# Graph attention and routed experts on one core: the last scatter, the zero rows and the preparation of the weights are put at other places

**Profile.** The page is one execution under the profiler, slowest core; times in us unless marked ns, Lnnn a source line. Parts: engine busy times, 40 slices in busy tenths (PEclk is TensorE's granted clock), DMA queues, the critical chain, the costliest instruction groups (busy, mean ns, idle before and its releaser), DMA issues.

```text
span 874.8 us, 19477 instructions
## 1 busy us (share of the span) xinstructions
PE 723.1 (83%) x4114; PEld 601.6 (69%) x4114; DVE 704.4 (81%) x2835; ACT 576.5 (66%) x1220; POOL 435.2 (50%) x447
## 2 busy tenths in 40 slices
PE   2887877787785460799999999999999999999990
PEld 1666766676675460588888888877888888888870
DVE  5689999999999890488888888877788878878870
ACT  2677767766775220577777777777777777777760
POOL 0004543453454613055655656666666657666663
PEclk9999999999997555799999999999999999999995
DMA  8612232421121286455674776788666556455320
GB/s 209 201 38 74 98 123 74 135 75 61 51 82 66 80 265 215 126 161 178 224 232 163 229 253 187 252 273 285 216 221 207 173 165 218 130 183 154 113 70 17
DMA packets 98785, 137.29 MB, mean 157 GB/s; under 512 B 11349, under 2 KB 79503, under 8 KB 98720
## 3 DMA queue, kind: packets, MB, share of 16 engines
q1 hardware_dynamic: 78944, 93.60, 34.6%
q0 software_dynamic: 18304, 42.39, 13.7%
q10 hardware_dynamic: 1472, 0.60, 0.3%
HBM read 53.19 MB, written 55.57 MB: 124 GB/s over the span
## 4 chain that ended last, share of the span: by engine, by line
PE 44%; issue 4%; SPq 4%; DMA 3%; POOL 3%; DVE 3%; ACT 1%; ACTq 0%; POOLq 0%; DVEq 0%
PE ps_l L1123 19%; PE ps_l L1135 18%; PE ps_x L1112 3%; PE ps_y L1144 3%; POOL out L1210 1%; SPq L1240 1%; DMA xs<-first_rows 1%; DVE hs L1192 1%; DMA second_rows<-xs 1%; SPq L1239 1%; POOL first_rows L111 1%; SPq L106 1%; DVE xs L1202 1%; DVE hs L1184 1%; DMA xs<-second_rows 1%
## 5 line engine op out<-in xcount | busy, mean ns | idle before, releaser
L1123 PE MATMUL ps_l<-xT,w1c 128*128 128x512 f32 x912 | 244.3, 403 | 2.1 <-DVE xT L1177 1.5
L111 POOL DMA_INDIRECT first_rows<-stage x128 | 126.3, 987 | 218.9 <-DVE stage L772 155.7
L1135 PE MATMUL ps_l<-hs,w2c 128*128 128x512 f32 x912 | 229.3, 400 | 0.0
L1192 DVE TENSOR_TENSOR hs<-hf,hs 128x512 fp32r<-128x512 f32 x304 | 211.0, 700 | 10.3 <-ACT hs L1164 2.2
L1216 POOL DMA_INDIRECT second_rows<-xs x152 | 152.7, 1005 | 121.2 <-DVE xs L1202 84.3
L1157 ACT ACTIVATE hf<-ps_l,bias 128x512 f32<-128x512 f32 x304 | 195.1, 689 | 21.8 <-DVE hs L1192 10.5
L1210 POOL DMA_INDIRECT out<-xs x152 | 154.2, 1015 | 87.8 <-DVE xs L1202 48.9
L1123 PEld LDWEIGHTS ps_l<-xT,w1c 128*128 128x128 f32 x912 | 166.9, 190 | 36.1 <-issue 2.9
L1135 PEld LDWEIGHTS ps_l<-hs,w2c 128*128 128x128 f32 x912 | 166.0, 189 | 32.6
L1184 DVE CAST hs<-hf 128x512 fp32r<-128x512 f32 x152 | 78.6, 517 | 76.7 <-ACT hf L1157 74.2
L1170 ACT ACTIVATE yT<-ps_l,bias 128x512 f32<-128x512 f32 x76 | 52.4, 690 | 99.9 <-PE ps_l L1135 99.9
(11 more groups left out here) (157 smaller groups left out, 999.2 us busy)
## 6 DMA issues: line engine op xcount, KB each, us to landing
xs<-first_rows SPq DMA_DIRECT2D x38, 520.0 KB, 4.0
xs<-second_rows SPq DMA_DIRECT2D x38, 516.0 KB, 3.9
w1c<-w1s SPq DMA_DIRECT2D x31, 512.0 KB
w2c<-w2s SPq DMA_DIRECT2D x31, 512.0 KB, 3.0
tok<-in_x SPq DMA_DIRECT2D x15, 512.0 KB, 5.0
first_rows<-zeros SPq DMA_DIRECT2D x8, 520.0 KB, 4.3
second_rows<-zeros SPq DMA_DIRECT2D x8, 516.0 KB, 5.7
second_rows<-xs POOLq DMA_INDIRECT x152
```

The lines of the kernel that those rows point to most:

```text
L111: nc.gpsimd.indirect_dma_start(out=firsts_dram, out_offset=bass.IndirectOffsetOnAxis(ap=stage[r][:, b, SLOT1:SLOT1 + 1].bitcast(I32), axis=0),
L1123: last = nc.tensor.matmul(ps_l1[c][:], w1c[r][:, a, c * P:(c + 1) * P], xT[r][:, b, :], start=(n == 0), stop=(n == 2))
L1135: last = nc.tensor.matmul(ps_l2[:], w2c[r][:, a, c * D:(c + 1) * D], hs[r][:, b, c, :], start=(c == 0 and n == 0), stop=(c == HC - 1 and n ...
L1192: nc.vector.tensor_tensor(hs[q % 2][:, 1, c, :], hf[c][:], hs[q % 2][:, 0, c, :].bitcast(F32), ALU.subtract).then_inc(low_ok, 1)
```

**Starting point.**

| what | value |
|---|---|
| time before | 881.99 us, median of 3 runs (879.57 to 884.93) |
| the profiled execution | 876.57 us, its span in the profile 874.8 us |
| TensorE busy | 723.1 us (83%) |
| VectorE busy | 704.4 us (81%) |
| ScalarE busy | 576.5 us (66%) |
| GpSimd busy | 435.2 us (50%) |
| window 100 to 180 us (octets) | of 80 us: VectorE 77.60, TensorE 61.89, ScalarE 57.41, GpSimd 37.64; granted TensorE clock 0.98 |
| window 325 to 350 us | of 25 us: VectorE 3.63, TensorE 0.00, ScalarE 1.49, GpSimd 7.68; granted clock 0.50 |
| window 450 to 650 us (tiles) | of 200 us: TensorE 197.83, VectorE 165.35, ScalarE 149.07, GpSimd 122.76; granted clock 1.00 |

**Computes.**

```python
# x: (128 graphs, 128 nodes, 128 features), adj: (128, 128)
x = x + gnn(layernorm(x), adj, W, a)
x = x + ffn(layernorm(x), Wr, br, ln_g, ln_b, W1, b1, W2, b2)

def gnn(h, adj, W, a):
    Wh = einsum('bnf,fo->bno', h, W)
    e = (Wh @ a[:128, 0])[:, :, None] + (Wh @ a[128:, 0])[:, None, :]
    e = where(e >= 0, e, 0.2 * e)
    e = where(adj == 0, -inf, e)
    return einsum('bij,bjo->bio', softmax(e), Wh)

def ffn(x, ...):                      # 16384 tokens, 8 experts, hidden 512, top 2
    logits = xt @ Wr + br
    top_p, top_idx = top_k(softmax(logits), 2)
    weights = top_p / top_p.sum(-1)
    xe = normalized(xt)[None] * ln_g[:, None] + ln_b[:, None]
    h = gelu(einsum('end,edh->enh', xe, W1) + b1[:, None])
    y = einsum('enh,ehd->end', h, W2) + b2[:, None]
    return sum over the two chosen experts of weight * y
```

**Modification.**

- GpSimd scatters the 16th octet in the graph layer's block too.
- The second buffer's zero rows behind each expert's rows are written by SyncE in the steps of tiles 1 to 5 of the next block, and SyncE waits for them at the step of tile NT1 - 3.
- The transposed vectors (columns) are made at the logits of octet 1, and the four bias products of expert e stand ahead of the logits of octet e + 2, in a part of the bank that holds the logits.
- GpSimd multiplies expert e's w1 by the layer norm's scale after the scatter of octet e + 2. ScalarE copies the high parts of w1 and w2 at the end of iteration e + 5. GpSimd subtracts them, for the remainders, after the scatter of octet e + 4. ScalarE's and VectorE's passes for this at the end of the block are gone.

```diff
         beyond = keep("beyond", [P, NT, CH], I32)
+        zeros = keep("zeros", [P, CH, R1])
+        tails = keep("tails", [1, 2, E], I32)
...
         scattered = [whole.enter_context(nc.semaphore(f"scattered{r}")) for r in range(NS)]
-        tails_zero = whole.enter_context(nc.semaphore("tails_zero"))
+        tails_zero = [whole.enter_context(nc.semaphore(f"tails_zero{l}")) for l in range(2)]
...
                          source[:, bass.ds(expert * width, width)]).then_inc(arrived[r], 16)
+
+        def zero_tail(sp, l, e):
+            rows, width = ((firsts_dram, R1), (seconds_dram, R2))[l]
+            base = (e - l) * CAP
+            row = sp.value_load(tails[0:1, l, e:e + 1], min_val=base, max_val=base + TOKENS)
+            sp.dma_start(rows[bass.ds(row, TILE), :].rearrange("(c p) r -> p c r", p=P),
+                         zeros[:, :, 0:width]).then_inc(tails_zero[l], 16)
...
         within = keep_to_route("within", [P, CH])
-        zeros = keep_to_route("zeros", [P, CH, R1])
         taken = keep_to_route("taken", [P, 2, E], BF16)
-        tails = keep_to_route("tails", [1, 2, E], I32)
...
             count_m = ps_m[:, 3 * OCT * E:3 * OCT * E + 2 * E]
+            cols_m = ps_m[:, 256:256 + NV]
+            b1_m = ps_m[:, 384:384 + E * HC]
...
             low1 = sem("low1")
+            scaled1 = sem("scaled1")
             high2 = sem("high2")
...
                         pe.wait_ge(rank_read, j)
+                    if h == 0 and j == WEIGHTS - 3:
+                        pe_columns(pe)
+                    if h == 0 and 0 <= j + 2 - WEIGHTS < E:
+                        pe_bias(pe, j + 2 - WEIGHTS)
                     for b in graphs(h):
...
                 yield True
+                if j == WEIGHTS - 3:
+                    dve_columns(dve)
+                    yield True
                 dve.wait_ge(lg_read, j + 1)
...
-            def pe_bias(pe):
-                pe.wait_ge(vecs_in, 64)
-                pe.wait_ge(u_read, 2 * NO)
-                nc.tensor.transpose(ps_u[0][:].rearrange("p b n -> p (b n)")[:, 0:NV], vecs[:],
-                                    ident[0:NV, 0:NV]).then_inc(cols_ps, 1)
+            def pe_counts(pe):
                 pe.wait_ge(all_taken, 1)
...
                                  stop=True).then_inc(count_ps, 1)
+
+            def pe_columns(pe):
+                pe.wait_ge(vecs_in, 64)
+                nc.tensor.transpose(cols_m, vecs[:], ident[0:NV, 0:NV]).then_inc(cols_ps, 1)
+
+            def pe_bias(pe, e):
                 pe.wait_ge(cols_ok, 1)
-                pe.wait_ge(wh_ok, 2 * NO)
-
-                for e in range(E):
-                    pe.wait_ge(raw1_in[e // 2], 16)
-                    for c in range(HC):
-                        mm = nc.tensor.matmul(ps_wh[:, 0, e * HC + c:e * HC + c + 1], raw1[:, e, c * P:(c + 1) * P],
-                                              cols[:, LB + e:LB + e + 1], start=True, stop=True)
-                    mm.then_inc(b1_ps, 1)
-
-            def act_weights2(act, experts):
-
-                for e in experts:
-                    act.wait_ge(raw2_in[e // 2], 32)
-                    nc.scalar.activation(w2s[:, e, 0, :], raw2[:, e, :], ACT.Copy).then_inc(high2, 1)
-
-            def act_weights1(act):
-
-                act.wait_ge(cols_ok, 1)
-                for e in range(E):
-                    act.wait_ge(raw1_in[e // 2], 16)
-
-                    nc.scalar.activation(w1s[:, e, 0, :], raw1[:, e, :], ACT.Copy,
-                                         scale=cols[:, LG + e:LG + e + 1]).then_inc(high1, 1)
+                pe.wait_ge(raw1_in[e // 2], 16)
+                for c in range(HC):
+                    mm = nc.tensor.matmul(b1_m[:, e * HC + c:e * HC + c + 1], raw1[:, e, c * P:(c + 1) * P],
+                                          cols[:, LB + e:LB + e + 1], start=True, stop=True)
+                mm.then_inc(b1_ps, 1)
+
+            def act_weights(act, e):
+                act.wait_ge(scaled1, e + 1)
+                nc.scalar.copy(w1s[:, e, 0, :], raw1[:, e, :]).then_inc(high1, 1)
+                act.wait_ge(raw2_in[e // 2], 32)
+                nc.scalar.copy(w2s[:, e, 0, :], raw2[:, e, :]).then_inc(high2, 1)
...
                 dve.wait_ge(cols_ps, 1)
-                nc.vector.tensor_copy(cols[:], ps_u[0][:].rearrange("p b n -> p (b n)")[:, 0:NV]).then_inc(cols_ok, 1)
+                nc.vector.tensor_copy(cols[:], cols_m).then_inc(cols_ok, 1)
                 dve.wait_ge(cols_ok, 1)
...
-            def dve_weights2(dve, experts):
-
-                for e in experts:
-                    dve.wait_ge(high2, e + 1)
-                    nc.vector.tensor_tensor(w2s[:, e, 1, :], raw2[:, e, :], w2s[:, e, 0, :].bitcast(F32),
-                                            ALU.subtract).then_inc(low2, 1)
-
-            def dve_weights1(dve):
-
-                for e in range(E):
-                    dve.wait_ge(high1, e + 1)
-                    dve.wait_ge(b1_ps, e + 1)
-                    nc.vector.scalar_tensor_tensor(w1s[:, e, 1, :], raw1[:, e, :], cols[:, LG + e:LG + e + 1],
-                                                   w1s[:, e, 0, :].bitcast(F32), ALU.mult,
-                                                   ALU.subtract).then_inc(low1, 1)
+            def dve_bias(dve):
                 dve.wait_ge(b1_ps, E)
-                nc.vector.tensor_tensor(bias[:, :, 0:HC],
-                                        ps_wh[:, 0, 0:E * HC].rearrange("p (e c) -> p e c", c=HC),
+                nc.vector.tensor_tensor(bias[:, :, 0:HC], b1_m.rearrange("p (e c) -> p e c", c=HC),
                                         cols[:, 0:B2].rearrange("p (e c) -> p e c", c=HC),
...
-            half_of_experts = (range(0, E // 2), range(E // 2, E))
-
-
+            def pool_scale(pool, e):
+                pool.wait_ge(b1_ps, e + 1)
+                nc.gpsimd.tensor_scalar(raw1[:, e, :], raw1[:, e, :], cols[:, LG + e:LG + e + 1], None,
+                                        ALU.mult).then_inc(scaled1, 1)
+
+            def pool_low(pool, e):
+                pool.wait_ge(high1, e + 1)
+                nc.gpsimd.tensor_tensor(w1s[:, e, 1, :], raw1[:, e, :], w1s[:, e, 0, :].bitcast(F32),
+                                        ALU.subtract).then_inc(low1, 1)
+                pool.wait_ge(high2, e + 1)
+                nc.gpsimd.tensor_tensor(w2s[:, e, 1, :], raw2[:, e, :], w2s[:, e, 0, :].bitcast(F32),
+                                        ALU.subtract).then_inc(low2, 1)
+
+            WEIGHTS = 4
...
                     act_norm2(act, i - 1)
-                if i in (NO - 1, NO):
-                    act_weights2(act, half_of_experts[i - NO + 1])
+                if 0 <= i - WEIGHTS - 1 < E:
+                    act_weights(act, i - WEIGHTS - 1)
...
                     dve_moments2(dve, i - 1)
-                if i in (NO, NO + 1):
-                    dve_weights2(dve, half_of_experts[i - NO])
                 streams = []
...
-                    for rows, width in ((firsts_dram, R1), (seconds_dram, R2)):
+                    for l, (rows, width) in enumerate(((firsts_dram, R1), (seconds_dram, R2))):
                         sp.dma_start(rows[NL * CAP:, :].rearrange("(c p) r -> p c r", p=P),
-                                     zeros[:, :, 0:width]).then_inc(tails_zero, 16)
+                                     zeros[:, :, 0:width]).then_inc(tails_zero[l], 16)
                     sp.wait_ge(tails_ok, 1)
-                    for l, rows, width in ((0, firsts_dram, R1), (1, seconds_dram, R2)):
-                        for e in range(l, NL + l):
-                            base = (e - l) * CAP
-                            row = sp.value_load(tails[0:1, l, e:e + 1], min_val=base, max_val=base + TOKENS)
-                            sp.dma_start(rows[bass.ds(row, TILE), :].rearrange("(c p) r -> p c r", p=P),
-                                         zeros[:, :, 0:width]).then_inc(tails_zero, 16)
+                    for n in range(NL):
+                        zero_tail(sp, 0, n)
...
                             load_weights(sp, e, t, w2c, w2all, 2 * HC * D, w2_in)
-                    sp.wait_ge(tails_zero, 16 * (2 * NL + 2))
+                    sp.wait_ge(tails_zero[0], 16 * (NL + 1))
...
                     iterations(lambda i, r: pe_iteration(pe, i, r))
-                    pe_bias(pe)
+                    pe_counts(pe)
...
                     iterations(lambda i, r: act_iteration(act, i, r))
-                    act_weights1(act)
...
                 def _(pool):
-                    for j in range(NO - 1):
+                    for j in range(NO):
                         pool_scatter(pool, j)
+                        if 0 <= j + 2 - WEIGHTS < E:
+                            pool_scale(pool, j + 2 - WEIGHTS)
+                        if 0 <= j - WEIGHTS < E:
+                            pool_low(pool, j - WEIGHTS)
...
                     dve.sem_inc(all_taken, 1)
-                    dve_columns(dve)
```

(9 more changed lines are left out.)

**Predicted.** Two stretches were to decide: SyncE's and GpSimd's path between octets and first tile, and VectorE's wait for logits in middle octets. About 25 us freed minus 13 us of cost gave 12 us gained: 870 us, range 859 to 881.

**Effect.** Run time went up by 1.8%.

The kernel got slower: 896.43 us (median of 4 runs, 894.66 to 898.46) against 880.78 us in the same sessions, a ratio of 1.0185 with a 95% interval of 1.0158 to 1.0211. The profiled execution took 898.46 us with a span of 896.6 us.

What follows compares the result with a forecast made beforehand.

Steps and rivals of the forecast that it cites:

- 13 us of new cost: Work returning in eight middle octets and beside the first tiles: 11 us for ScalarE and TensorE, 2 us for GpSimd and zero writes.
- What would be freed: Between octets and first tile, and near the octets' end: zero writes, scatter and VectorE's subtractions leave the path, about 25 us.
- its 12.1: Before the first load of rows: the last octet's scatter would run beside the planning, freeing 12.1 us.
- GpSimd's passes and the zero rows together: Pressure of GpSimd's 24 passes on VectorE, and zero writes beside the first tiles: 2 us added as an estimate.
- The ring of ScalarE and TensorE: Choice, norm, transpose, logits in eight middle octets: 2.0 us an octet, 16 us in all, counted at two thirds, 11 us.
- the full price: In eight middle octets, TensorE's four products at 0.9 us and ScalarE's two copies at 1.1 us each octet, 16 us.
- The zero rows beside the tiles: The second buffer's zero writes beside the first tiles: part of the 2 us estimate shared with GpSimd's passes.
- The strongest way to the other side: In the octets: full 16 us ring, plus 1.5 us an octet from GpSimd's passes, 12 us; near 885 us, slower.

**Why the prediction was wrong.**

The prediction gave 870 us, by 25 us freed around the end of the octets against 13 us of new cost; 896.43 us was measured. The main cause of the slowdown: the work moved into the octets, above all GpSimd's 24 passes and ScalarE's 16 copies, made the octets 38 us longer, while everything that left the end of the block and the pause gave back only 24 us; the tiles lost 6 us more. With the scatter and the zero rows moved alone the kernel took 864.53 us against 880.45 before; with all of the weights' work moved as well it took 896.43. "The octets" below is the time from the first to the last octet's slots: 239.9 us before, 274.8 after, and 236.6 if only VectorE's subtractions had left them.

The trace splits the 38 us. After the change VectorE was busy for 254.7 us of the octets, 27.5 us more than the 227.2 us without GpSimd's passes: it stood still inside its own instructions. Its waits for the logits grew from 2.9 us before to 13.8 us.

- **What would be freed, about 25 us: right.** Between the last octet's slots and the first tile's transpose the trace shows 45.2 us before and 24.5 us after, and the last three octets are 3.3 us shorter without VectorE's subtractions: 24.0 us in all. The scatter alone returned 8.0 us of its 12.1; 2.7 us of the difference is that the zero rows beside it are issued more slowly.
- **GpSimd's passes and the zero rows together, estimated at 2 us: the step that failed most.** The prediction had no row for these passes and put their pressure on VectorE at next to nothing. The passes took 33 us of GpSimd's time (8 of 1.61 us and 16 of 1.27 us), beside a VectorE that had 97% of each octet filled. With the passes alone in the octets, 29 us of them, the octets grew by 25.2 us, all of it VectorE's busy time; taken out of the changed kernel they gave 14.9 us of octets, less because the waits for the logits then grow. The trace after the change has the stop itself:

```profile
176.65 1.65 POOL L913 TENSOR_SCALAR w1s<-w1s,cols 128x512 f32<-128x512 f32 x1
...
177.71 3.09 DVE L654 SCALAR_TENSOR_TENSOR root<-tiny,seed 128x24 f32<-128x24 f32 x1
...
178.28 1.25 POOL L918 TENSOR_TENSOR w1s<-w1s 128x512 fp32r<-128x512 f32 x1
179.50 1.25 POOL L921 TENSOR_TENSOR w2s<-w2s 128x512 fp32r<-128x512 f32 x1
...
181.66 0.14 DVE L654 SCALAR_TENSOR_TENSOR seed<-tiny,root 128x24 f32<-128x24 f32 x1
```

  The same line takes 3.09 us beside the passes and 0.14 us a microsecond after them. Each of the eight pairs of subtractions has one such VectorE instruction, of 2.74 to 3.27 us, 24.5 us together. The scaling passes did much less: no VectorE instruction that met one of them alone took over 0.70 us. A profile counts such a stop as busy time, so VectorE's waits do not show it; its mean duration does. The Trainium skill, "SBUF — State Buffer", section "Who interferes with whom", says that a VectorE instruction with two SBUF inputs contends with a GpSimd instruction that reads SBUF, not with one that only writes it, and that contention is for an exclusive lock. The trace agrees beside the subtractions, with its 3.09 us, and with GpSimd's passes made memsets, which read nothing, the same line took 0.16 us. Beside the scaling passes of 1.58 to 1.66 us, which read SBUF too, it doesn't: the 0.70 us says that VectorE was not shut out for the whole pass.
- **The ring of ScalarE and TensorE, at most 16 us, counted at 11: the place was right, the size too small.** The ring is the loop in which the choice of experts waits for the logits, these for the transpose and the norm, and the norm for the choice before; the prediction took the durations of ScalarE's copies and TensorE's products put into it as its ceiling. With the passes left out the octets took 260.0 us, 23 us over the 236.6 they would have taken unchanged. Split: TensorE's products alone cost 2.6 us where the full price was put at 7 us, ScalarE's copies beside them another 20.7 us where it was put at 9. A copy pair of 1.1 us stood between the norm and the copy that feeds TensorE. TensorE then paused for 2.48 us instead of 1.44, and behind one such pause its granted clock fell from 1.00 to 0.50, so the next products took 1.92 us where 1.10 was usual. From 110 to 250 us the granted clock was 0.98 before, 0.95 with the products alone, and 0.87 with products and copies. VectorE's waits for the logits rose by 20.1 us between these last two, from 5.9 to 26.0 us. A ring's price was thus not bounded by the durations put into it. How much of it the clock took is open, and so is what started its falls: with GpSimd's passes alone in the octets the granted clock was 0.85 and VectorE's waits for the logits were 3.3 us in all.
- **The costs do not add.** The passes alone cost 25.2 us, the products alone 2.6, the copies on top of the products 20.7; all together cost 38, not 48.5. The passes cost VectorE the same beside the other work as alone (27.5 us of busy time for 33 us of passes, and 25.2 us for 29), but VectorE's waits for the logits are 13.8 us with them and 26.0 us without: while VectorE stands still, the logits catch up.
- **The zero rows beside the tiles: more than counted.** With the scatter and the zero rows moved and the weights' work left in place, two early tiles take 9.8 and 7.8 us instead of 6.4, 4.8 us together, because two blocks of zeros precede a load of rows in SyncE's queue. It pays nonetheless: with the zero rows moved as well the kernel took 864.53 us, against 871.65 with the scatter alone. After the whole change these two take 9.9 and 8.1 us, 5.1 us of the tiles' 6.4; the rest lies in scattered tiles of 7 to 8 us and wasn't followed.
- **The strongest way to the other side** (the full ring, and 1.5 us an octet for GpSimd, 885 us) had the right mechanisms, but too small: it charged 28 us where the octets lost 38 and the tiles 6.

What stays open: ScalarE's copies were never run alone in the octets, so their 20.7 us is the difference between a kernel with products and copies and one with products, and the split of it between the bare delay and the lower clock was not measured. The traces give a hint: with products and copies, two octets at a granted clock of 1.00 took 1.0 and 1.9 us more than the 16.8 us of an unchanged one, and five at 0.75 to 0.91 took 2.5 to 5.4 us more. Nor was it tried to put the copies at a place where ScalarE idles, such as its waits of up to 3.8 us (in the kernel before) for the products that the copy wh reads. The scaling passes were never run without the subtractions either, so their small price is read from two octets and from the lengths of VectorE's instructions.

**What to carry to other kernels.**

Work for GpSimd is not free beside a full VectorE: count a GpSimd pass over SBUF at its whole duration on VectorE until a run shows otherwise. Here a pair of subtractions of 2.1 us cost an octet 2.5 to 2.7 us, and a scaling pass of 1.6 us only 0.5 us. When a loop of engines has little slack, ask what stands directly before the instruction that feeds TensorE, and look at the granted clock there: 1.1 us of copies cost 2.6 us an octet. Moving independent DMA work out of a barrier's shadow was the good part of this change, 16 us for the scatter and the zero rows; a change made of several parts is best timed part by part.

**What was not expected of the hardware.**

- VectorE did not get in between two GpSimd passes that follow each other: one instruction of 24 columns lasted from 177.71 to 180.80 us, over the end of one pass and the whole of two more.
- Beside a scaling pass of GpSimd (a tensor_scalar, 1.58 to 1.66 us) VectorE's instructions went on, the longest of them taking 0.70 us.
- A memset by GpSimd, which reads nothing, also held VectorE's tensor_scalars in SBUF: six of six, for 0.69 to 1.57 us (usually 0.16), while instructions with two inputs kept their length unless they stood behind one.
- GpSimd's subtraction of a 128x512 tile took 1.27 us with two different inputs, and 1.03 us when both were the same tile; scaling it by a column of factors, with one tile as input, took 1.61 us.
